# Three moves in the program order of a state-space and expert kernel on one core

### Which function is being tuned?

```python
x = x + attn(layernorm(x))
# attn: proj = x @ W_in.T gives z, xc, dt_raw and B, C of each head
Bm = bc[..., 0, :] / sqrt(sum(bc[..., 0, :] ** 2) + 1e-8)      # Cm likewise
def step(carry, inp):
    y, v = carry
    denom = 1.0 + dt * kdamp + dt ** 2 * A
    v = (v - dt * A * y + dt * u * Bv) / denom
    y = y + dt * v + dt * u * By
    o = einsum('bhpn,bhn->bhp', y, Cy) + einsum('bhpn,bhn->bhp', v, Cv)
    return (y, v), o
out = (o + skip * u) * silu(z) @ W_out.T
x = x + ffn(layernorm(x))      # router, top 2 of 8 experts, shared expert
```

### Which lines change?

On TensorE `sums` moves from the end of the iteration that holds the tile's last item to the next iteration, directly behind `proj` (lag 0 becomes 1); ScalarE copies the result in the same iteration as before, k + 1. On VectorE `state_sum` moves from in front of `pair` to behind `products` in the same iteration. The matmuls of the denominators, two heads at a time, move from iterations 9 and 12 to 10 and 14, on TensorE and ScalarE.

```diff
--- before.py
+++ after.py
@@ -72,7 +72,7 @@
 FREE_AFTER = (6, 7)
 
 
-PRODUCTS, COPIES, SUMS, NORMS, NORMS_C, TAIL, TAIL_O, TAIL_T, OUT = 1, 2, 0, 2, 4, 4, 5, 6, 7
+PRODUCTS, COPIES, SUMS, NORMS, NORMS_C, TAIL, TAIL_O, TAIL_T, OUT = 1, 2, 1, 2, 4, 4, 5, 6, 7
 MASK, UBAR, GATES, TILE_OUT, STATE_SUM, STATE = 2, 3, 5, 6, 7, 3
 MID_STEPS = KP + OUT + 1
 
@@ -87,7 +87,7 @@
 
 (F_STATS, F_XN, F_XNT, F_LOGITS, F_EXP, F_LOG1P, F_ROWS, F_SCAN, F_CENTRE) = (
     0, 2, 4, 5, 6, 7, 8, 16, 18)
-DENS_AT = (9, 12)
+DENS_AT = (10, 14)
 ROWS = 32
 WARM = (22, 3, 15)
 
@@ -355,12 +355,12 @@
                 plan(what, 0, i)
         for g in range(NG):
             for k in range(STEPS_OF[g]):
+                for tile in due(g, k, SUMS):
+                    plan("sums", tile)
                 for tile in due(g, k, NORMS):
                     plan("norms", tile)
                 for tile in due(g, k, NORMS_C):
                     plan("normsC", tile)
-                for tile in due(g, k, SUMS):
-                    plan("sums", tile)
                 if g + 1 < NG:
                     plan_early(g + 1, k)
                     for what, at in (("u", L_U), ("z", L_Z)):
@@ -762,6 +762,8 @@
 
                     if 2 <= k + 1 < KP:
                         proj(KP * g + k + 1)
+                    for tile in due(g, k, SUMS):
+                        sums(tile)
                     for tile in due(g, k, TAIL_O) if g < EARLY else ():
                         tail_O(tile)
                     for tile in due(g, k, NORMS):
@@ -776,8 +778,6 @@
                         tail_T(tile)
                     if 0 <= k - PRODUCTS < KP:
                         gv(KP * g + k - PRODUCTS)
-                    for tile in due(g, k, SUMS):
-                        sums(tile)
                     if g + 1 < NG:
                         front_early(g + 1, k)
                         if k == L_U:
@@ -1069,7 +1069,7 @@
                         norms_copy(tile)
                     for tile in due(g, k - 1, NORMS_C):
                         norms_C_copy(tile)
-                    for tile in due(g, k - 1, SUMS):
+                    for tile in due(g, k, SUMS):
                         sums_copy(tile)
                     for tile in due(g, k - 1, TAIL):
                         rts_copy(tile)
@@ -1528,15 +1528,15 @@
                 dve.wait_ge(fill, FILL_OPS * (g + 1))
                 dve.wait_ge(fill_p, POOL_FILL_OPS * (g + 1))
                 for k in range(STEPS_OF[g]):
-                    for tile in due(g, k, STATE_SUM):
-                        if tile % GT < GT - 1:
-                            state_sum(tile)
                     if k < KP:
                         pair(KP * g + k)
                     for tile in due(g, k, TILE_OUT):
                         tile_out(tile)
                     if k < KP:
                         products(KP * g + k)
+                    for tile in due(g, k, STATE_SUM):
+                        if tile % GT < GT - 1:
+                            state_sum(tile)
                     if 2 * DS + k < EXPERT_SLOT + NX * EXPERT_SLOTS:
                         between(g, 2 * DS + k)
                     if 0 <= k - MASK < KP:
```

### What did one profiled run look like?

The page is one execution under the profiler, slowest core; times in us unless marked ns, Lnnn a source line. Parts: engine busy times, 40 slices in busy tenths (PEclk is TensorE's granted clock), DMA queues, the critical chain, the costliest instruction groups (busy, mean ns, idle before and its releaser), DMA issues.

```text
span 521.7 us, 9720 instructions
## 1 busy us (share of the span) xinstructions
PE 429.5 (82%) x3297; PEld 338.4 (65%) x3297; DVE 444.7 (85%) x1265; ACT 241.9 (46%) x482; POOL 287.3 (55%) x367
## 2 busy tenths in 40 slices
PE   6840259996989969897889969898789969988997
PEld 5530158774756658675757658676666758876986
DVE  6799988878999999878999999978999999787632
ACT  1621227443475526442575526452565624443463
POOL 2047887657108777559108687567306686776000
PEclk9795559999999989999999989999999999998999
DMA  7500000200000001100000000020000000000000
GB/s 219 176 1 0 1 1 2 81 4 1 1 0 3 0 2 42 56 28 3 0 1 1 1 1 21 25 60 2 1 0 2 1 1 22 1 1 1 3 11 11
DMA packets 14798, 10.25 MB, mean 20 GB/s; under 512 B 1800, under 2 KB 13969, under 8 KB 14621
## 3 DMA queue, kind: packets, MB, share of 16 engines
q1 hardware_dynamic: 14746, 9.63, 6.1%
HBM read 8.55 MB, written 1.07 MB: 18 GB/s over the span
## 4 chain that ended last, share of the span: by engine, by line
DVE 42%; PE 34%; POOL 10%; issue 9%; ACT 4%; DMA 1%; SPq 0%; DVEq 0%; POOLq 0%; ACTq 0%
DVE tpA L1316 6%; PE BC L621 5%; DVE GV L1316 5%; DVE xr L1464 5%; PE HB L524 4%; DVE BC L1327 4%; PE GV L643 3%; PE HB L581 3%; POOL rinv L1686 3%; POOL big L1648 2%; DVE GV L1327 2%; DVE mm L1364 2%; PE HB L631 2%; POOL vt L1651 2%; PE OO L702 2%
## 5 line engine op out<-in xcount | busy, mean ns | idle before, releaser
L621 PE MATMUL BC<-xnT,winT 128*128 128x128 f32 x512 | 76.8, 298 | 48.7 <-ACT pr L940 29.7
L621 PEld LDWEIGHTS BC<-xnT,winT 128*128 128x128 f32 x512 | 67.6, 206 | 59.9 <-issue 32.6
L1648 POOL TENSOR_TENSOR big<-mm 128x256 f32<-128x256 f32 x64 | 50.2, 785 | 51.6 <-DVE mm L1364 48.1
L1671 POOL TENSOR_SCALAR uT<-uT,skipT 128x512 f32<-128x512 f32 x8 | 17.0, 2132 | 80.5 <-DVE w L1449 53.1
L573 PE MATMUL HB<-xnT,w 128*128 128x512 f32 x108 | 52.0, 603 | 3.7 <-ACT gtm L1027 2.1
L1660 POOL TENSOR_TENSOR mm<-ab,pr 128x256 f32<-128x256 f32 x48 | 41.3, 884 | 17.6 <-ACT pr L940 17.6
L1362 DVE TENSOR_TENSOR mm<-BC,pr 128x512 f32<-128x512 f32 x64 | 44.2, 690 | 5.7
L964 ACT ACTIVATE big<-GV 128x256 f32<-128x256 f32 x60 | 23.1, 384 | 55.9 <-PE GV L646 54.7
L1651 POOL TENSOR_TENSOR vt<-mm 128x256 f32<-128x256 f32 x64 | 48.0, 750 | 0.0
L643 PE MATMUL GV<-big,vt 128*128 128x128 f32 x256 | 44.3, 298 | 4.3 <-POOL vt L1651 4.1
L1364 DVE TENSOR_TENSOR mm<-BC,pr 128x512 f32<-128x512 f32 x64 | 43.5, 680 | 0.0
(11 more groups left out here) (221 smaller groups left out, 1107.0 us busy)
## 6 DMA issues: line engine op xcount, KB each, us to landing
ab<-dt_rows SPq DMA_DIRECT2D x12, 256.0 KB, 4.2
xr<-in_x SPq DMA_DIRECT2D x4, 256.0 KB, 4.6
winT<-in_w_inT SPq DMA_DIRECT2D x1, 1024.0 KB, 5.9
w<-in_rw SPq DMA_DIRECT2D x1, 1024.0 KB
out<-xr SPq DMA_DIRECT2D x3, 256.0 KB, 2.3
taps<-in_dw_wT SPq DMA_DIRECT2D x1, 512.0 KB, 3.6
w<-in_sw SPq DMA_DIRECT2D x2, 128.0 KB
out<-xr SPq DMA_DIRECT2D x2, 128.0 KB, 1.8
```

The source lines that it names most:

```text
L621: last = pe.matmul(b[:, j * TS:(j + 1) * TS], winT[:, col:col + NS], xt, start=True, stop=True)
L1648: pool.tensor_tensor(wt[q % 8][:], m[:, 0], m[:, 3], ALU.add)
```

### What were the times without the change?

| what | before |
|---|---|
| time, median of 3 (lowest to highest) | 523.27 us (522.83 to 528.24) |
| the profiled execution: its time, its span | 523.46 us, 521.7 us |
| PE (TensorE matmul) busy | 429.5 us, 82% |
| PEld (weight load) busy | 338.4 us, 65% |
| DVE (VectorE) busy | 444.7 us, 85% |
| ACT (ScalarE) busy | 241.9 us, 46% |
| POOL (GpSimd) busy | 287.3 us, 55% |
| chain that ended last, by engine | DVE 42%, PE 34%, POOL 10%, issue 9%, ACT 4%, DMA 1% |

### What was expected?

No engine alone at its limit; VectorE's order of work, with short waits, sets the pace. 523.3 - 3.5 (state's addition) + 4 (sums of squares) - 1.5 (denominators) = 522.3 us, range 515.5 to 528 us.

### Did it help?

About level: a run takes 0.38% less time than it did.

The changed kernel took 522.56 us (median of 22 runs, 520.82 to 524.74), the kernel before 524.8 us in the same comparison. The ratio is 0.9962, with a 95% interval of 0.9945 to 0.9980: 2.0 us faster (524.8 x 0.0038). One execution of the kernel before took 1441.81 us and is left out of the ratio. The profiled execution took 522.58 us, with a span of 520.9 us.

A forecast was written before the change was run, and what follows sets the result against it.

The forecast's parts named there:

- The denominators: TensorE: their matmuls leave an iteration where TensorE waited 0.93 us for the bank; 1.5 us gained over three groups.
- sums of squares: Behind the projections, they start the next item's square about 1.0 us later; of 8 us gross, 4 us lost.
- state's addition: Behind the products, VectorE does 1.7 us of work while TensorE finishes transposing into RR; 3.5 us gained.
- The item of iteration 9: In the first three groups the step-size polynomial covers this item against the late square; no separate size given.

### Why was the prediction right in its sum and wrong in its terms?

The forecast was 522.3 us with no change of over 1%: a gain of 1.0 us. The kernel took 522.56 us and gained 2.0 us (ratio 0.9962, 0.9945 to 0.9980), inside the range. That the sum held is luck: moved alone, the three parts measured -0.3, +5.2 and -6.4 us where the forecast had -3.5, +4 and -1.5, and the errors of +3.2, +1.2 and -4.9 us nearly cancel.

**The main cause.** The denominators' matmuls moved from iterations 9 and 12 to 10 and 14. That alone gained 6.4 us (ratio 0.9878, 0.9842 to 0.9914), and the move of the sums of squares gave back more than half of what the other two gain together: alone it cost 5.2 us (1.0100, 1.0065 to 1.0134), and without it the changed kernel took 520.02 us and not 522.56. The third move, of the state's addition, made no difference by itself (0.9994, 0.9976 to 1.0012). The three alone add up to -1.5 us, and together they measured -2.0 us.

**The state's addition, forecast 3.5 us gained: wrong, and the step that failed.** The prediction read VectorE's waits of up to 1.8 us for RR, the bank with the transposed state, as a matter of VectorE's order, to be filled with the products. With the addition moved alone, the wait at item 14 went from 1.83 us for RR to 1.81 us for the item's square, and over the run the waits for squares rose by 5.5 us (7.9 to 13.4) as those for RR fell by 5.7 (6.1 to 0.4). TensorE was late with both, because the denominators stood ahead of them: with these moved instead, the wait for RR fell to 0.58 us. The wait named an engine, and the question to put was what TensorE had done just before.

**The denominators, forecast 1.5 us gained: right direction, a quarter of the size.** Only TensorE's own wait for a PSUM bank ahead of them (0.93 us) was counted. Not counted were the 1.13 us of matmuls behind it, which held up the output projection that VectorE waited 0.7 to 1.0 us for; the state's products, which in the new place no longer met GpSimd's additions (0.68 instead of 0.95 and 1.21 us); and 1.25 us of the wait for RR. The first pair alone gained 2.3 us, the second alone 2.9 us.

**The sums of squares, forecast 4 us lost: right mechanism, a little small.** ScalarE's square needs the projection, which it reads, and the sums, which read the buffer that it overwrites. It was forecast to come about 1.0 us later at item 13 of group 1; it came 1.56 us later against the products of item 11 (3.90 instead of 2.34 us), as ScalarE's order has a copy of 0.59 us between the row copy, which now comes late, and the square. With this move alone VectorE started 0.9 us later at item 5 and 1.35 us later at item 13, of which 0.8 came back at item 14. The kernel took 5.2 us more, and putting the sums back in the changed kernel brought 2.8 us (0.9962 to 0.9908). The item of iteration 9 lost nothing in the first three groups (2.21 us behind at items 8 and 9 of group 1) and 0.6 us in the last one, as forecast.

**Not in the forecast: TensorE's clock.** At the ends of groups 1 and 2 the granted clock fell to a mean of 0.72 over 6 us, where the kernel before had 1.00, and each took 1.5 us of lead; in the last group it was the other way, for 1.2 us. So at these three places the changed kernel's trace lost 1.8 us net by the clock.

### What carries over to other kernels?

When an engine waits, look at what its releaser was doing before it, and not only at what the waiting engine could do meanwhile: moving the waiting instruction changed the name of the wait and left its length (1.83 and 1.81 us), and moving the producer's side work took it away. Side work on a producer belongs in an iteration in which nobody waits for that producer. A composite change should be taken apart when its sum is near zero: here one of three moves held all of the gain, and the kernel with it alone took 517.66 us against 522.56 us for all three.

### What did the runs show of the hardware?

- TensorE's lower clock falls in different places of the same work: it lay at the ends of groups 1 and 2 in the changed kernel (mean 0.72 over 6 us) and in the last group in the kernel before, behind the same 1.70 of 3.00 us of busy time and the same wait of 1.23 us in the one place looked at. Such a stretch at a group's end was worth 1.2 to 1.8 us (1.8 with the denominators moved alone, -4.56 to -2.72). Executions of one kernel differ as well: the kernel before took 523.5 to 524.5 us at a mean clock of 0.941 and 528.0 to 528.1 us at 0.932. Changes of 2 us in this kernel are of that size, so one trace does not decide them.
- VectorE's products of 128x512 with both inputs in SBUF took 0.68 us ahead of GpSimd's additions, and 0.95 and 1.21 us beside them, where one of those took 1.18 us instead of 0.73 us. Each ended 0.5 to 0.6 us behind the other engine's last, as if they took turns; no run here separates that from both being slowed. Over the run VectorE's busy time fell by 3.0 us in the changed kernel with no instruction less, 2.4 us of it in these products and their sum.
